# Pooling order of a two-layer convolution and attention kernel: one tile per attention head, four fold buffers, in-place normalisation

## The edit

The reductions of the next image's tiles move in VectorE's program: none between `image1` and `lengths1`, and tile h inside head h for all 8 heads. Pool's folded rows get four buffers in place of two. The normalised tile is written over the pooled one, so that pooling the next image waits for the products that read it (`v`), and normalising waits for the last sum of its own tiles. ScalarE's, Pool's and SyncE's orders stay.

```diff
-        xn = carve(TPB * LOW).rearrange("p (t l) -> p t l", t=TPB)
+        xn = pooled[0]
-        fours = [carve(PH * W) for _ in range(2)]
+        fours = [carve(PH * W) for _ in range(4)]
...
-                if begun(n - 2):
-                    pool.wait_ge(vector_pool.sem, vector_pool.at(n - 2, "pool"))
-                four = fours[s % 2]
+                if begun(n - 4):
+                    pool.wait_ge(vector_pool.sem, vector_pool.at(n - 4, "pool"))
+                four = fours[s % 4]
...
             def pool1(b, s):
                 dve.wait_ge(pool_fold.sem, pool_fold.at(b * TPB + s, "fours"))
                 if s == 0 and begun(b - 1):
-                    dve.wait_ge(vector_imagestats.sem, vector_imagestats.at(b - 1, f"xn{TPB - 1}"))
-
-                dve.tensor_reduce(pooled[0][:, s, :], fours[s % 2].rearrange("p (l e) -> p l e", e=4),
+                    dve.wait_ge(tensor_qkv.sem, tensor_qkv.at(b - 1, "v"))
+
+                dve.tensor_reduce(pooled[0][:, s, :], fours[s % 4].rearrange("p (l e) -> p l e", e=4),
...
-                if begun(b - 1):
-                    dve.wait_ge(tensor_qkv.sem, tensor_qkv.at(b - 1, "v"))
+                dve.wait_ge(vector_pool.sem, vector_pool.at(b * TPB + TPB - 1, "sum"))
...
-            def next_tiles(b):
-                for s in range(EARLY):
-                    pool1(b, s)
-
-            def image_step(b, more=True):
+            def image_step(b):
 
                 for h in range(HEADS):
                     head_max((b - 1) * HEADS + h, h)
-                    if EARLY + h < TPB:
-                        pool1(b, EARLY + h)
+                    pool1(b, h)
                     head_scale((b - 1) * HEADS + h)
                 finish1(b - 1)
                 image1(b)
-                if more:
-                    next_tiles(b + 1)
                 lengths1(b)
 
             for s in range(TPB):
                 pool1(0, s)
             image1(0)
-            next_tiles(1)
             lengths1(0)
             image_step(1)
-            with dve.Fori(2, B - 1) as b:
+            with dve.Fori(2, B) as b:
                 image_step(b)
-            image_step(B - 1, more=False)
```

## The computation

```python
# layer 0; x is _gn(x): group normalised over 32 channels and all pixels
xr = x.reshape(b, c, PH, fh, PW, fw).mean(axis=(3, 5))        # 16, 1024, 16, 16
qkv = jnp.einsum('bchw,oc->bohw', xr, w_qkv)
q, k, v = jnp.split(qkv, 3, axis=1)                            # 8 heads of 32 channels, 256 pixels
q, k = _l2norm(q), _l2norm(k)
attn = jax.nn.softmax(jnp.einsum('bhld,bhmd->bhlm', q, k) * temperature, axis=-1)
out = jnp.einsum('bhlm,bhmd->bhld', attn, v)
out = jax.image.resize(out, (b, TD, h, w), method='bilinear')
out = batchnorm(jnp.einsum('bchw,oc->bohw', out, w_proj))
x = x + out
# layer 1: group norm, gates from row and column means, 3x3 depthwise conv, a 2-D FFT, sigmoid, product
```

## The kernel as it stood

| | before |
|---|---|
| time, median of 3 runs | 9241.67 us (9230.61 to 9246.66) |
| the profiled execution: its own time; its span | 9251.4 us; 9249.6 us |
| busy: PE, DVE, ACT, POOL | 77%, 59%, 54%, 16% of the span |
| DVE L862, idle before it | 1365.4 us over 128, ended by POOL L524 |
| ACT L615, idle before it | 1256.4 us over 256, ended by DVE L914 |
| granted TensorE clock, mean | 0.813 |

### Its profile

One profiled execution on the slowest core, in us unless ns is written; L12 is line 12 of the kernel. 1 busy time (PEld: TensorE's weight loads), 2 busy tenths in 40 slices (PEclk: granted clock), 3 DMA queues, 4 the chain that ended last, 5 costly groups with the idle time before them and its releaser, 6 DMA issues.

```text
span 9249.6 us, 145272 instructions
## 1 busy us (share of the span) xinstructions
PE 7118.7 (77%) x47494; PEld 5690.9 (62%) x47494; DVE 5492.3 (59%) x10763; ACT 5041.0 (54%) x7159; POOL 1439.9 (16%) x1066
## 2 busy tenths in 40 slices
PE   1554454454457789999999999999999999999998
PEld 1332332333234477777777777777777777777776
DVE  1222222222224467777777777777777777777776
ACT  2222222222220067777777777777777777777776
POOL 6344434434440200000000000000000000000000
PEclk8565555556556789899998999999999988999998
DMA  5222222222211523232333333323333323333332
GB/s 194 92 96 98 101 84 101 101 83 107 96 57 29 120 97 107 98 108 102 111 103 106 107 107 107 105 102 104 108 110 108 110 97 107 107 107 107 107 107 92
DMA packets 625820, 945.97 MB, mean 102 GB/s; under 512 B 491536, under 2 KB 525424, under 8 KB 593008
## 3 DMA queue, kind: packets, MB, share of 16 engines
q1 hardware_dynamic: 625664, 945.36, 29.7%
q0 software_dynamic: 112, 0.05, 0.0%
HBM read 623.39 MB, written 321.91 MB: 102 GB/s over the span
## 4 chain that ended last, share of the span: by engine, by line
issue 55%; PE 20%; POOL 14%; DVE 5%; ACT 4%; POOLq 0%; SPq 0%; DMA 0%; DVEq 0%; ACTq 0%
POOL arena L519 6%; PE pair L1515 4%; PE pair L1599 3%; POOL arena L524 3%; PE pair L1582 3%; DVE arena L1071 2%; PE pair L1625 2%; POOL arena L527 2%; PE pair L1556 1%; ACT arena L743 1%; PE pair L1592 1%; DVE arena L1166 1%; PE pair L1495 1%; POOL arena L529 1%; ACT arena L726 1%
## 5 line engine op out<-in xcount | busy, mean ns | idle before, releaser
L1515 PE MATMUL pair<-turn,arena 128*128 128x164 f32 x8192 | 1293.4, 309 | 115.1 <-ACT arena L743 66.5
L1515 PEld LDWEIGHTS pair<-turn,arena 128*128 128x128 f32 x8192 | 1156.2, 190 | 301.8 <-issue 198.3
L1556 PE MATMUL pair<-dft_row,arena 128*128 128x128 f32 x8192 | 1031.2, 279 | 114.7 <-ACT arena L715 114.7
L1556 PEld LDWEIGHTS pair<-dft_row,arena 128*128 128x128 f32 x8192 | 954.3, 192 | 133.1 <-ACT arena L715 125.6
L862 DVE TENSOR_REDUCE arena<-arena 128x256 f32<-128x1024 f32 x128 | 156.2, 1220 | 1365.4 <-POOL arena L524 1365.4
L1582 PE MATMUL pair<-arena,dft_col 64*128 64x256 f32 (+1 forms) x8192 | 905.0, 376 | 0.0
L1071 DVE SCALAR_TENSOR_TENSOR arena<-arena,pair 128x1024 f32<-128x1024 f32 x512 | 623.2, 1217 | 423.3 <-PE pair L1486 410.0
L1582 PEld LDWEIGHTS pair<-arena,dft_col 64*128 64x128 f32 x8192 | 782.4, 187 | 88.5
L615 ACT ACTIVATE arena<-pair,arena 128x256 f32<-128x256 f32 x256 | 119.2, 471 | 1256.4 <-DVE arena L914 1256.4
L519 POOL TENSOR_TENSOR arena<-arena 128x2048 f32<-128x2048 f32 x128 | 576.2, 4501 | 1360.5 <-ACT arena L598 1360.5
L1599 PEld LDWEIGHTS pair<-shifts,arena 128*128 128x128 f32 x3840 | 642.5, 265 | 185.3 <-issue 110.0
(11 more groups left out here) (230 smaller groups left out, 12975.9 us busy)
## 6 DMA issues: line engine op xcount, KB each, us to landing
arena<-in_x SPq DMA_DIRECT2D x256, 2048.0 KB, 7.7
out<-arena SPq DMA_DIRECT2D x512, 512.0 KB, 4.0
arena<-low SPq DMA_DIRECT2D x768, 68.0 KB, 2.4
low<-arena SPq DMA_DIRECT2D x96, 256.0 KB, 2.7
map_turn<-arena SPq DMA_DIRECT2D x256, 64.0 KB, 1.5
arena<-map_turn SPq DMA_DIRECT2D x1024, 16.0 KB
col_sums<-arena SPq DMA_DIRECT2D x32, 256.0 KB, 3.1
arena<-col_sums SPq DMA_DIRECT2D x128, 64.0 KB, 3.8
```

Of the source, the lines that this page charges most:

```text
L1515: ins = mm(at_, X[u][:, (c0 + c) * P:(c0 + c + 1) * P], turn[:, :], start=True, stop=True)
L1556: ins = mm(bank[2 + 2 * (k % 2) + c // 4][:, (c % 4) * P:(c % 4 + 1) * P], data, dft_row[:, :], start=True, stop=True)
```

## Expected

VectorE's order was taken to set the first stage's pace, standing still for Pool at eight places. Savings of 24.6 and 40 us, given as 64.5 us for 15 images (967 us), made 8275 us, lowered to 8255, between 8140 and 8340.

## Timing with the edit

New time over old: 0.8914, so faster.

The changed kernel takes 8237.92 us (median of 4 runs, 8221.35 to 8246.25), where the kernel before took 9238.86 us in the runs beside it: a ratio of 0.8914, 95% interval 0.8898 to 0.8931. The profiled execution took 8246.25 us, its span is 8244.5 us.

The account below looks back on a forecast made before the run.

Parts of the forecast that it names:

- Without reductions ahead of the lengths their products can follow v: Between normalising and the lengths: VectorE no longer waits for folds 0 to 3, saving 24.6 us an image.
- Without the waits in heads 0 to 3: Heads 0 to 3: three gaps of 9.5 us saved, and about 11.6 us before the first transpose, 40 us an image.
- Heads paced by TensorE at 7.6 us: Attention heads: TensorE's own work sets 7.6 us a head, and 1.7 us of reducing hides behind it.
- Pool ready in time: Pool's folds: about 10.05 us a tile, tiles 4 to 7 by 1068 to 1098, the last some 5 us early.
- The slower case: First stage: folds do not run ahead, all eight reductions wait, 17.1 us a head, about 9440 us; chance of slower 0.02.
- The allowance of 20 us for a higher granted clock: First stage: closer transposes may get more than half clock, capped at about 8 us an image; 8275 lowered to 8255 us.

## Looking back

### Why the prediction was right

The main cause: before, VectorE's program placed the pooling of the next image where each reduction had to stand still for Pool's fold, ahead of the lengths and in heads 0 to 3, with TensorE and ScalarE behind it. The new order asks for each tile when it has long been folded. With that order alone put back, four buffers and in-place normalising kept, the kernel took 9240.02 us, the time of the kernel before (0.9997, 0.9985 to 1.0008).

The forecast was 8255 us (8140 to 8340); measured were 8237.92. The sum behind it, 64.5 us for each of 15 images off the time before, gave 8275 us, and 20 us were taken off for a higher clock. The mechanism held. That the forecast came nearer than its sum was luck, as the clock in the heads did not rise (below).

Point by point, for an image, from the timelines of both kernels; these are the lines of the kernel before, the first fold, the transposes of heads 0 and 7 and the next first fold:

```profile
1014.59 4.52 POOL L519 TENSOR_TENSOR arena<-arena 128x2048 f32<-128x2048 f32 x1 [47.33 <-ACT arena L598]
...
1093.88 1.11 PE L1381 MATMUL pair<-ident,arena 128*128 128x128 f32 x4 [15.26 <-DVE arena L922]
...
1173.44 1.09 PE L1381 MATMUL pair<-ident,arena 128*128 128x128 f32 x4
...
1192.40 4.52 POOL L519 TENSOR_TENSOR arena<-arena 128x2048 f32<-128x2048 f32 x1 [47.01 <-ACT arena L598]
```

| stretch of one image | before, us | after, us | saved, us | forecast |
|---|---|---|---|---|
| first fold to the lengths' products | 47.89 | 23.12 | 24.8 | 24.6 |
| to head 0's transpose | 31.40 | 19.44 | 12.0 | 11.6 |
| to head 7's transpose | 79.56 | 51.22 | 28.3 | 28.5 |
| to the next image's first fold | 18.96 | 19.07 | -0.1 | 0 |
| sum | 177.81 | 112.85 | 65.0 | 64.5 |

The forecast's terms add up to 64.7; its text has 64.5. 15 times the measured 65.0 us are 975 us; the whole first stage got 974.6 us shorter in the traces.

- Without reductions ahead of the lengths their products can follow v, 24.6 us earlier: right. The products that start the lengths follow the v products directly (827.80 against 820.89 + 7.07 us).
- Without the waits in heads 0 to 3, three gaps between heads shrink from 17.1 to 7.6 us, and head 0 saves one wait: right. Moving only tiles 4 to 7 to heads 4 to 7 saved 616 us of the first stage (8617.32 us in all). Taking the four early reductions behind the lengths, with the heads' waits left in, saved 322 us (8885.70 us in all).
- Heads paced by TensorE at 7.6 us, with 1.7 us of reducing hidden: right. Seven gaps took 51.22 us, six of 7.6 to 7.7 and the last of 5.5; before, gaps without a reduction took 7.6 us, and the last 5.5 too. In each head TensorE still waits 0.8 us for VectorE's copy of the transposed probabilities, before and after.
- Pool ready in time, the last fold some 5 us early: right. Head 7's reduction starts at 895.34 us, 5.3 us after its fold has ended:

```profile
887.69 2.35 POOL L524 TENSOR_TENSOR arena<-arena 128x1024 f32<-128x1024 f32 x1 [0.17 <-POOL arena L519]
```

By the forecast's own times (fold at 1098, head 7's transpose at 1109, 3.1 us behind its reduction) it was 8 us; Pool took 10.1 to 10.5 us for each of tiles 1 to 6 in place of 10.05. The slower case, in which all eight reductions wait (9440 us), did not come: past the first image none waited. That four buffers are what leaves Pool free was weighed too high: with two buffers the kernel took 8264.16 us, and the first stage's trace grew by 20 us.

- The allowance of 20 us for a higher granted clock in the heads was wrong in its reason. The heads keep half of the clock (1.2 GHz) with gaps of 7.6 us as with gaps of 17.1 us. The following rows are windows of one image of the changed kernel: lengths' products, heads 0 to 3, heads 4 to 7 (us; busy time and instructions of each engine; then granted clock, DMA share, GB/s).

```profile
827.80:829.70 1.90, 1.88 (x5) 0.57 (x3) 0.69 (x1) 0.00 (x0) 1.75 (x2) 1.00 0.61 121
841.60:870.10 28.50, 22.62 (x68) 14.11 (x68) 15.65 (x27) 18.47 (x24) 27.21 (x17) 0.50 0.54 204
870.10:898.50 28.40, 25.27 (x78) 15.61 (x78) 18.61 (x28) 5.37 (x17) 21.84 (x16) 0.50 0.60 222
```

The kernel before in the corresponding stretches, lengths' products and heads 4 to 7:

```profile
1062.47:1066.30 3.83, 3.78 (x4) 1.18 (x4) 0.00 (x0) 0.01 (x1) 0.00 (x0) 0.50 0.67 287
...
1145.20:1173.40 28.20, 25.06 (x76) 15.52 (x77) 8.29 (x20) 5.37 (x17) 0.19 (x1) 0.50 0.14 58
```

Only the lengths' products gained clock: full (2.4 GHz), right behind a stretch of matmuls, and 1.9 us of work; before, after 24.6 us without work, half and 3.8 us.

- The mis-sized term is what lies behind the first stage, which the sum took as unchanged. In the traces the first stage gives 974.6 us, against 967 in the sum; the medians differ by 1001. The other 26 us or so (30.6 in the two traces) came from layer 1, whose text did not change: from its first matmul to the end it took 6013.4 us before and 5982.8 after. One group of 3840 matmuls in it was busy for 666.9 us before and 650.0 after. With the old order put back layer 1 took 6006.9, and with two buffers or with only one half of the new order 5959.0 to 5982.6, at a granted clock of 0.92 to 0.93 throughout. Runs of one kernel differ as much (9223.79 to 9262.01 us before, 8240.48 to 8284.29 with two buffers), and of the runs before, the shortest has the highest mean granted clock (0.816) and the longest the lowest (0.811). On the other hand the interval of the ratio stands for about 988 to 1018 us saved, and 974.6 lies outside it. So scatter alone is unlikely, if the first stage is equally long in every run, which one trace of each kernel cannot show. Why layer 1 should be shorter stays open.

### What to carry to other kernels

When one engine reduces what another prepares, read in the timeline how long each reduction stands still, and put it where its input has long been there and another engine sets the pace; here that was worth 65 of 178 us an image without a single instruction less. Work out the producer's schedule under the new order to its last tile: here it left 5 us of slack, and no wait moved elsewhere. Buffers are the smaller part: with two instead of four the new order lost 20 us of the first stage's 975, and four with the old order gained nothing.

### What the runs showed of the hardware

VectorE and Pool, now busy together, get in each other's way on some instructions. In the changed kernel's timeline a fold of Pool and the scaling of the probabilities overlap:

```profile
872.49 1.21 DVE L862 TENSOR_REDUCE arena<-arena 128x256 f32<-128x1024 f32 x1
...
872.81 4.52 POOL L519 TENSOR_TENSOR arena<-arena 128x2048 f32<-128x2048 f32 x1
...
874.26 3.48 DVE L921 TENSOR_SCALAR arena<-arena 128x256 f32<-128x256 f32 x2
...
897.11 0.62 DVE L921 TENSOR_SCALAR arena<-arena 128x256 f32<-128x256 f32 x2
```

The two scalings (L921) take 0.62 us while Pool is idle and 3.48 beside the fold: they end at 877.74, 0.41 us after the fold does (877.33), as if the first had to wait for its end. The reduction (L862), which also lies under the fold, keeps its 1.21 us. In the lengths, too, the products of two SBUF tensors got slower, beside Pool: L906 from a median of 482 to 1359 ns, L909 from 685 to 1209. In the image shown these three instructions (L906 twice, L909) took 1.9 us more than before, as much as the lengths' products gained by the clock. Summed over all, the scalings grew most, from 103.7 to 179.5 us; with the other two lines they account for the 89 us by which VectorE's busy time rose with the same instructions. By the Trainium skill, "SBUF — State Buffer", section "SBUF: two separate sides", Pool and those VectorE instructions that run in a two-port mode, or that read two SBUF tensors while Pool's reads SBUF too, share one pair of ports as an exclusive lock, held for the whole instruction. The times above agree with that, but the profile shows no port mode, so that the scaling, which reads one SBUF tensor, runs in such a mode is not shown. No run here took Pool's work away to prove it. In this kernel it costs little, since TensorE sets the pace of the heads: the gap between the transposes of heads 3 and 4, where the 3.48 us fall, grew from 7.59 to 7.67 us (870.13 to 877.80). With two fold buffers in place of four, where the scalings of head 2 took 4.73 us, the gap from head 1's transpose to head 2's grew to 8.9 us.
